# Self attention with stationary values and ScalarE sums; cross-attention weights split inside the first cross batch

## The edit

The values become stationary: for each head one 128-column window of a wider tile, zeros but for the head's high and low value columns, so the four heads of a group are stacked on the output's partitions and the output is born turned. The probabilities move. High and low parts of the output are added by ScalarE (copy) and VectorE (add). The sums of the exponentials come from ScalarE's `accum_out`; VectorE takes reciprocals, TensorE turns them (`R`), and VectorE multiplies. The normalization of the input moves from VectorE to GpSimd. The products no longer alternate with dense ones, and the order of the steps is new. The separate block for the cross weights goes; the weights are split in pieces within the steps before and in the first cross batch, whose inputs are loaded ahead during self attention.

```diff
-BLOCKS1 = [(0, 0, 0), (0, 1, 0), (0, 1, 1), (1, 0, 0), ...
-PE1 = ([("S", 0), ("pO", 0), ("val", 1), ("pO", 1), ("nz", 0), ("nz", 1)] + turns_of(0) + [("pot", 0), ("pot", 1)]
-       + [("S", 1), ("nproj", 0), ("O", 0, 0), ("nproj", 1), ("O", 1, 0)] + turns_of(1) + [("py", 0)]
-       + [("S", 2), ("O", 0, 1), ("nproj", 2), ("O", 1, 1), ("nproj", 3)] + turns_of(2) + [("py", 1)]
-       + [("S", 3), ("O", 0, 2), ("nval", 0), ("O", 1, 2)] + [("nturn", i) for i in range(4)] + turns_of(3))
+BLOCKS1 = [(j, t, a) for j in range(4) for t in range(T) for a in range(t + 1)]
+PE1 = ([("S", 0), ("val", 1), ("nz", 0), ("nz", 1), ("pV", 3), ("pR", 3), ("nproj", 0)] + turns_of(0)
+       + [("S", 1), ("py", 0), ("py", 1), ("V", 0), ("R", 0)] + turns_of(1)
+       + [("S", 2), ("nproj", 1), ("nproj", 2), ("V", 1), ("R", 1)] + turns_of(2)
+       + [("S", 3), ("nturn", 0), ("nproj", 3), ("nturn", 1), ("V", 2), ("R", 2), ("nturn", 2), ("nval", 0), ("nturn", 3)] + turns_of(3))
...
 # ScalarE
-                                last = act.activation(probs[:, j, S_COL[t]], S_ps[:, j, S_COL[t]], ACT.Exp, bias=negmax[:, t, j:j + 1])
+                            last = act.activation(probs[:, j, S_COL[t]], S_ps[:, j, S_COL[t]], ACT.Exp, bias=negmax[:, t, j:j + 1],
+                                                  accum_out=sums[:, g % 2, t, j:j + 1])
+                    elif kind in ("V", "pV"):
...
+                        for i in range(2):
+                            last = act.activation(low_o[high_rows[i], :], ps[high_rows[1 - i], i * L:(i + 1) * L], ACT.Copy)
+                    elif kind in ("ohi", "pohi"):
...
+                        act.activation(oTh[:, g, :], o[g % 2][:, :], ACT.Copy).then_inc(s["o_hi"], 1)
 # VectorE
-                dve.reciprocal(rsum[:, g % 2, t, :], each[:, :, D1])
-                dve.tensor_reduce(osum[:, g % 2, t, :, :], R_ps[ring.bank(step)][:, 0:8 * WIDE] ...
+                        dve.reciprocal(rec[:, g % 2, :, :, :], sums[:, g % 2, :, :].unsqueeze(3).to_broadcast([P, T, 4, D1])).then_inc(s["rec_ready"], 1)
+                            last = dve.tensor_tensor(o[g % 2][h, :], ps[h, i * L:(i + 1) * L], low_o[h, :], ALU.add)
+                        dve.tensor_tensor(o[g % 2][:, :], o[g % 2][:, :], ps[:, 0:L], ALU.mult).then_inc(s["r_dve"], 1)
 # TensorE
-                    if low:
-                        last = pe.matmul(to[:, 0:WIDE], pTl[g % 2][:, block_no, :], v[a][:, h, 0:WIDE], start=False, stop=a == t)
-                    else:
-                        last = pe.matmul(to[:, 0:2 * WIDE - 2], pTh[g % 2][:, block_no, :], v[a][:, h, 0:2 * WIDE - 2], start=a == 0, stop=False)
+            def values(ps, step):
+                for j in range(4):
+                    to = ps[:, j // 2 * L:(j // 2 + 1) * L]
+                    for a in range(T):
+                        blocks = slice(BLOCKS1.index((j, a, a)) if a else BLOCKS1.index((j, 0, 0)), BLOCKS1.index((j, T - 1, a)) + 1)
+                        for n, pT in enumerate((pTh, pTl)):
+                            last = pe.matmul(to[:, a * P:L], v[a][:, g, j * P:(j + 1) * P], pT[g % 2][:, blocks, :],
...
+                            last = pe.transpose(ps[:, t * P:(t + 1) * P], rec[:, g % 2, t, :, :].rearrange("p j d -> p (j d)"), ident[:, :])
 # cross attention
+FIRST_PIECES = {("nx", 3): V_PIECES[0], ("nprj", 0): [piece(0, 1), piece(1, 1)]}
+BODY_PIECES = {("prj", m): [piece(0, m + 1), piece(1, m + 1)] for m in range(1, PAIRS - 1)}
+BODY_PIECES |= {("T", m, 0): [piece(3, m - 1)] if m else V_PIECES[1] for m in range(PAIRS)}
+BODY_PIECES |= {("nprj", 0): [piece(3, PAIRS - 1)]}
+                    if kind == "w":
+                        act.wait_ge(w_in[i], 16)
+                        act.activation(at_piece(wh, step), at_piece(raw, step), ACT.Copy, scale=D2 ** -0.5 if i == 0 else 1.0).then_inc(s["w_hi"], 1)
+                    if kind == "w":
+                        dve.wait_ge(s["w_hi"], SPLITS.index(step) + 1)
...
+                            dve.tensor_tensor(low, whole, high, ALU.subtract).then_inc(s["w_lo"], 1)
-            @block.vector
-            def _(dve):
-                for n in (0, 2, 3, 4):
...
-                        low = dve.tensor_tensor(wl[i][:, tiles, :], where, fp(wh[i][:, tiles, :]), ALU.subtract)
```

More of the change, by code:

```diff
@@ L100 @@
[L100 to L105, removed]
@@ L106, with parts_of @@
-POOL1 = ([("pO", 0), ("pO", 1), ("split", 0), ("split", 1), ("base",), ("nproj", 0), ("nproj", 1), ("O", 0, 0), ("O", 1, 0), ("nstat", 2),
-          ("nproj", 2), ("O", 0, 1), ("O", 1, 1), ("nproj", 3), ("pstat",), ("O", 0, 2), ("O", 1, 2)])
-RING1 = ("nz", "nproj", "nval", "val", "nturn", "pO", "O", "T", "pot", "py")
+def parts_of(g, *js):
+    return [("S", g, j) for j in js]
+PE1 = ([("S", 0), ("val", 1), ("nz", 0), ("nz", 1), ("pV", 3), ("pR", 3), ("nproj", 0)] + turns_of(0)
+       + [("S", 1), ("py", 0), ("py", 1), ("V", 0), ("R", 0)] + turns_of(1)
+       + [("S", 2), ("nproj", 1), ("nproj", 2), ("V", 1), ("R", 1)] + turns_of(2)
+       + [("S", 3), ("nturn", 0), ("nproj", 3), ("nturn", 1), ("V", 2), ("R", 2), ("nturn", 2), ("nval", 0), ("nturn", 3)] + turns_of(3))
@@ new lines @@
+ACT1 = (parts_of(0, 0, 1) + [("nz", 0), ("nz", 1)] + parts_of(0, 2) + [("pV", 3)] + parts_of(0, 3) + [("pohi", 3), ("split", 0)] + turns_of(0)
+        + [("split", 1)] + parts_of(1, 0, 1, 2, 3) + [("V", 0)] + turns_of(1)
+        + [("ohi", 0)] + parts_of(2, 0, 1, 2, 3) + [("V", 1)] + turns_of(2)
+        + [("ohi", 1), ("nturn", 0)] + parts_of(3, 0, 1) + [("nturn", 1)] + parts_of(3, 2) + [("V", 2), ("nturn", 2)] + parts_of(3, 3)
+        + [("ohi", 2), ("nturn", 3)] + turns_of(3))
+POOL1 = [("base",), ("pohi", 3), ("split", 0), ("nproj", 0), ("split", 1), ("nstat", 2), ("ohi", 0), ("nproj", 1), ("pstat",), ("nproj", 2),
+         ("ohi", 1), ("nproj", 3), ("ohi", 2)]
@@ L110 @@
+RING1 = {"nz": 1, "nproj": 1, "nval": 1, "val": 1, "nturn": 1, "pV": 1, "V": 1, "pR": 1, "R": 1, "T": 1, "py": 2}
 RBANKS = 4
 FIRST_PE1 = ([("nz", 0), ("nz", 1)] + [("nproj", i) for i in range(4)] + [("nval", 0)] + [("nturn", i) for i in range(4)])
-FIRST_DVE1 = [("nstat", 0), ("nnorm", 0), ("nz", 0), ("nz", 1), ("nproj", 0), ("nproj", 1), ("nproj", 2), ("nproj", 3), ("nval", 0),
-              ("nstat", 1), ("nnorm", 1)] + [("nturn", i) for i in range(4)]
+FIRST_DVE1 = [("nstat", 0), ("nz", 0), ("nz", 1), ("nproj", 0), ("nproj", 1), ("nproj", 2), ("nproj", 3), ("nval", 0),
+              ("nstat", 1)] + [("nturn", i) for i in range(4)]
@@ L120, in without @@
     return [st for st in order if st[0][0] != letter and (st[0], letter) != ("base", "p")]
-FINISH_PE1 = [("pO", 0), ("pO", 1), ("pot", 0), ("pot", 1), ("py", 0), ("py", 1)]
+FINISH_PE1 = [("pV", 3), ("pR", 3), ("py", 0), ("py", 1)]
 FINISH_DVE1 = FINISH_PE1 + [("pstat",), ("pnorm",)]
-FINISH_ACT1 = [("pot", 0), ("pot", 1)]
-FINISH_POOL1 = [("pO", 0), ("pO", 1), ("base",), ("pstat",)]
+FINISH_ACT1 = [("pV", 3), ("pohi", 3)]
+FINISH_POOL1 = [("base",), ("pohi", 3), ("pstat",)]
 def ring_uses(order):
-    return sum(st[0] in RING1 for st in order)
+    return sum(RING1.get(st[0], 0) for st in order)
 USES_FIRST, USES_0, USES_BODY = ring_uses(FIRST_PE1), ring_uses(without(PE1, "p")), ring_uses(PE1)
@@ L171, in __init__ @@
         self.shift = (self.base if isinstance(b, int) else uses_before(1)) % RBANKS
-        ring = [st for st in order_of(b, PE1, FIRST_PE1, FINISH_PE1) if st[0] in RING1]
-        self.place = {st: n for n, st in enumerate(ring)}
+        self.place, n = {}, 0
+        for st in order_of(b, PE1, FIRST_PE1, FINISH_PE1):
+            if st[0] in RING1:
+                self.place[st] = n
+                n += RING1[st[0]]
     def bank(self, step):
@@ L182, in freed, with self_attention @@
     def freed(self, step):
-        return self.use(step) + RBANKS
+        return self.use(step) + RING1[step[0]] - 1 + RBANKS
 assert USES_BODY % RBANKS == 0
-def self_attention(nc, x, gamma, beta, weights, biases, rope, x1, ahead):
+def self_attention(nc, x, gamma, beta, weights, biases, rope, x1, ident, ahead):
     with ExitStack() as ctx:
@@ L317, in self_attention @@
         qkl = [sb(f"a_qkl{w}", [P, QUADS, L], F32R) for w in range(2)]
-        v = [sb(f"a_v{t}", [P, HEADS, 2 * WIDE], F32R) for t in range(T)]
+        v = [sb(f"a_v{t}", [P, QUADS, 4 * SPAN], F32R) for t in range(T)]
         vfull = [sb(f"a_vfull{t}", [P, D]) for t in range(T)]
@@ L324, in self_attention @@
         probs = sb("a_probs", [P, 4, 3 * P])
+        sums = sb("a_sums", [P, 2, T, 4])
+        rec = sb("a_rec", [P, 2, T, 4, D1])
         pTh = [sb(f"a_pTh{i}", [P, 4 * UNITS1, P], F32R) for i in range(2)]
         pTl = [sb(f"a_pTl{i}", [P, 4 * UNITS1, P], F32R) for i in range(2)]
[L327 to L331, removed]
+        low_o = sb("a_low_o", [P, L])
+        o = [sb(f"a_o{i}", [P, L]) for i in range(2)]
+        oTh, oTl = sb("a_oTh", [P, KT, L], F32R), sb("a_oTl", [P, KT, L], F32R)
         bn = sb("a_bn", [P, 2, T, 6])
```

(197 more changed lines are left out.)

140 lines of the change are left out of this document (48 added, 92 removed).

## What the kernel has to compute

```python
xn = (x - mu) * rsqrt(var + eps) * ln_gamma + ln_beta
q, k = rope(heads(xn @ Wq + bq)), rope(heads(xn @ Wk + bk));  v = heads(xn @ Wv + bv)
scores = einsum('bhid,bhjd->bhij', q, k) / sqrt(32)          # causal mask
out = einsum('bhij,bhjd->bhid', softmax(scores), v)          # -> (B, L, 512)
x = layernorm(x + (x + out @ Wo + bo))
# then cross attention: q = x @ Wq, k = ctx @ Wk, v = ctx @ Wv (512 x 1024), out @ Wo (1024 x 512)
```

## The kernel as it stood

| | |
|---|---|
| time, median of 3 runs | 3594.59 us (3594.42 to 3597.2) |
| the profiled execution | 3593.38 us, span 3591.8 us |
| busy over the span | PE 95%, DVE 50%, ACT 44%, POOL 35% |
| mean granted TensorE clock | 0.98 of full speed |
| 120 to 500 us (self attention, clock 1.00): busy of 380 us | PE 370.00, DVE 262.63, ACT 161.43, POOL 209.25 |
| the same stretch: reductions `a_osum` (8 per batch) | 60, so 7.5 batches |
| 860 to 900 us, four stretches of 10 us: PE busy | 5.42, 0.00, 0.00, 0.44 |
| experts' 128x256 products `e_H` | 3 groups of 2048 |

### One profiled run, no edit

How to read it: one execution, slowest core, us unless ns; L and a number is a source line. 1 busy time by engine, 2 the same in 40 slices (tenths; PEclk the granted TensorE clock), 3 DMA queues, 4 the chain that set the end, 5 groups by cost and what they waited for, 6 DMA issues and landing times. The chain is left out here.

```text
span 3591.8 us, 70923 instructions
## 1 busy us (share of the span) xinstructions
PE 3418.2 (95%) x23991; PEld 3033.9 (84%) x23991; DVE 1805.0 (50%) x3774; ACT 1579.0 (44%) x3695; POOL 1249.3 (35%) x1748
## 2 busy tenths in 40 slices
PE   6999999995999999999999959999999999999998
PEld 5888888885888888888888849989998988988987
DVE  4676666665566666666566542332224343334231
ACT  2444444444556665666566632332224343334331
POOL 3555555552344444444444401121112122121111
PEclk8999999997999999999999979999999999999999
DMA  2010011003100110011011031311114332323321
GB/s 84 24 35 25 27 35 35 29 23 135 42 35 29 41 41 29 35 41 37 33 35 40 19 131 53 136 63 53 53 53 143 127 137 81 109 89 135 104 94 44
DMA packets 97818, 225.76 MB, mean 63 GB/s; under 512 B 7792, under 2 KB 8048, under 8 KB 97776
## 3 DMA queue, kind: packets, MB, share of 16 engines
q1 hardware_dynamic: 83952, 174.89, 13.9%
q0 software_dynamic: 13824, 50.34, 3.9%
HBM read 165.40 MB, written 59.80 MB: 63 GB/s over the span
## 5 line engine op out<-in xcount | busy, mean ns | idle before, releaser
L1577 ACT ACTIVATE e_hf<-e_H,e_b1cur 128x256 f32<-128x256 f32 x512 | 215.0, 472 | 903.6 <-PE e_H L50 903.0
L48 PE MATMUL e_H<-e_xh,e_w1h 128*128 128x256 f32 x2048 | 580.6, 283 | 25.7 <-DVE e_xl L1665 13.0
L1640 DVE TENSOR_TENSOR e_hl<-e_hf,e_hh 128x512 fp32r<-128x512 f32 x256 | 165.5, 688 | 836.4 <-ACT e_hh L1583 836.4
L49 PE MATMUL e_H<-e_xl,e_w1h 128*128 128x256 f32 x2048 | 580.3, 283 | 0.0
L50 PE MATMUL e_H<-e_xh,e_w1l 128*128 128x256 f32 x2048 | 580.2, 283 | 0.0
L48 PEld LDWEIGHTS e_H<-e_xh,e_w1h 128*128 128x128 f32 x2048 | 393.4, 192 | 33.5 <-issue 15.9
L48 PE MATMUL e_Y<-e_w2h,e_hh 128*128 128x512 f32 x1024 | 401.4, 392 | 3.7 <-DVE e_hl L1640 3.2
L49 PE MATMUL e_Y<-e_w2l,e_hh 128*128 128x512 f32 x1024 | 401.0, 392 | 0.0
L50 PE MATMUL e_Y<-e_w2h,e_hl 128*128 128x512 f32 x1024 | 399.3, 390 | 0.0
L49 PEld LDWEIGHTS e_H<-e_xl,e_w1h 128*128 128x128 f32 x2048 | 393.5, 192 | 4.6
L50 PEld LDWEIGHTS e_H<-e_xh,e_w1l 128*128 128x128 f32 x2048 | 393.5, 192 | 0.0
(11 more groups left out here) (216 smaller groups left out, 8549.4 us busy)
## 6 DMA issues: line engine op xcount, KB each, us to landing
e_raw<-in_L_ffn_W_dram SPq DMA_DIRECT2D x64, 1024.0 KB, 7.7
e_xraw<-x2T SPq DMA_DIRECT2D x32, 512.0 KB, 3.3
e_acc<-x POOLq DMA_DIRECT2D x32, 512.0 KB, 4.2
x<-e_acc POOLq DMA_DIRECT2D x32, 512.0 KB, 3.1
out_dram<-e_res POOLq DMA_DIRECT2D x32, 512.0 KB, 3.2
a_xs<-in_x_dram SPq DMA_DIRECT2D x17, 512.0 KB, 3.4
x<-c_acc SPq DMA_DIRECT2D x17, 512.0 KB, 2.8
x2T<-c_outT SPq DMA_DIRECT2D x17, 512.0 KB, 2.9
```

The source lines that it names most:

```text
L48: pe.matmul(out, sh, mh, start=first, stop=False)
L49: pe.matmul(out, sh, ml, start=False, stop=False)
L1577: last = act.activation(hf[j][:, a, :], H_ps[2 * (c % 2) + j][:, a * L:(a + 1) * L], ACT.Gelu, bias=b1cur[:, FT * c + 2 * j + a:FT * c + 2 ...
L1640: dve.tensor_tensor(hl[c % 2][:, 2 * j:2 * j + 2, :], hf[j][:, :, :], fp(hh[c % 2][:, 2 * j:2 * j + 2, :]), ALU.subtract).then_inc(s["h_lo ...
```

## A guess before measuring

The prediction took TensorE to set the pace in self attention. It summed 56 us of removed work, minus 10 given back, plus 16 at the seam, to 62 us, so 3533 us, 8 times in 10 between 3505 and 3570.

## Timing with the edit

The kernel now needs 0.51% less time.

The kernel after takes 3575.38 us (median of 5 runs, 3573.97 to 3580.16) beside 3594.42 us for the kernel before in the same runs: ratio 0.9949, 95% interval 0.9934 to 0.9963. It is 19 us faster; 62 us were forecast.

What follows compares the result with a forecast made beforehand.

Steps and rivals of the forecast that it cites:

- What leaves TensorE, 3.5 us a batch: Self attention: fewer, narrower value products and no output transposes take 3.5 us per batch off TensorE, 56 us in 16 batches.
- The seam, 16 us: Between the attentions: TensorE's 34 us wait for split cross weights shrinks as splits run beside the first batch; 16 us gained.
- the 12 and the 6: Costs kept at the seam: about 12 us for last normalization, store and change of blocks; some 6 for pieces delaying cross attention.
- The other engines ... stay at or under some 70% busy: Self attention: the other engines take on sums, copies and the normalization, yet stay at or under some 70% busy.
- I give back 0.6 us per batch: Self attention: less matmul work between scores and their transposes, about 7.5 us against a softmax chain of 5 to 6; 10 us lost.
- 16 equal batches: Self attention: the saving and the give-back per batch were each counted for all 16 batches, 56 us and 10 us.
- The way to the other side: Self attention: ScalarE's longer exponentials and lost interleaving stall TensorE 1.5 us before every group's transposes, 96 us, giving 3619 us; slower 0.08.

## Afterwards

### Why the prediction was wrong

The whole measured gain, 19 us of 3594, comes from the seam between the two attentions. There TensorE stood still for 34.1 us while a block of its own split the cross weights; with the splits moved into the first cross batch it stands still for 8.3 us. That is shown by a run: the old self attention with only this seam rebuilt takes 3573.4 us, as much as the whole change (3575.4). The rebuilt self attention brings nothing in all, though it takes over 3 us a batch of matmul work away. The largest single reason is VectorE's new reciprocal of 256 elements, 1.75 us four times a batch. With 8 elements and a copy in its place, and nothing else changed, the kernel takes 3551.2 us: 24 us come back. Some 13 us more are lost in the first and the last batch, by the two timelines.

- *What leaves TensorE, 3.5 us a batch*: right. A group's 16 products take 1.88 us (1.9 forecast), and the turned reciprocals 0.25. From the time from batch to batch (50.47 us before, 49.58 after) and the waits of TensorE in it (1.25 and 3.5), matmul work fell by (50.47 - 1.25) - (49.58 - 3.5) = 3.1 us a batch. That still counts short stalls as work: the same products in the kernel with the small reciprocal leave 48.03 - 2.9 = 45.1 us between the waits instead of 46.1, by which the work fell by 4.1.
- *The seam, 16 us*: right in kind and nearly in size. The cross attention starts 25.4 us earlier, its first batch gives 7.1 back, and 1.6 come at the change to the experts: 20 net. 12 us had been kept for the last normalization and the store, and the wait is 8.3; 6 had been allowed for the split weights in the first batch. The prediction names no row for the 12 and the 6.
- *"The other engines ... stay at or under some 70% busy"*: this step failed. The sum had no term for VectorE at all: I counted its new work without a price for the reciprocal, and the only one in the trace of before worked on 4 elements (175 ns). Over 256 elements it takes 1745 ns. VectorE rose from 69% to 79% busy. The new waits of TensorE are many and small, and most of them end with VectorE: 21.6 of 27.0 us between 120 and 500 us. Not all of these are VectorE's lateness: for 12.1 us TensorE waits for the adds of its own value products, before which VectorE itself waits for ScalarE's copy, and these 12.1 us are the same with the small reciprocal.
- *"I give back 0.6 us per batch"*: mis-sized as well, by the same cause for the most part. This was to pay for a new order of steps that leaves less matmul work between scores and their transposes. The waits grew by 2.3 us a batch, so the time from batch to batch fell by 0.89 us and not by 2.9. Of the 2.0 us missing, the small reciprocal returns 1.55 (48.03 us). What holds the rest isn't settled. The natural suspect is those 12.1 us: the third transposes of a group wait for the PSUM bank that the value product still holds. It was removed in one of its two places, and most of the waits moved to another step (3570.9 us, not told apart from 3575.4; with the small reciprocal 3550.5 against 3551.2). With both places changed the kernel took 3597.2 us, since TensorE then waited up to 1.9 us a batch for GpSimd's low parts of the values, and behind such a wait the granted clock stood at 0.50 for 3.4 us. A new wait for GpSimd's turned queries and keys, 5.4 us between 120 and 500 us, was not tested.
- *16 equal batches*: wrong at both ends, about 13 us that the sum didn't have. At the start GpSimd now clears the wide value tiles and normalizes the input, and the first batch has no projection of an earlier batch to fill TensorE. The start, kernel before and then after:

```profile
29.13 1.00 DVE L512 TENSOR_SCALAR a_xs<-a_xs,a_mv,a_rstd 128x512 f32<-128x512 f32 x2 [1.47 <-POOL a_rstd L388]
30.28 1.94 PE L685 MATMUL a_R<-a_ident,a_xs 128*128 128x128 f32 x8 [9.71 <-DVE a_xs L512]
```

```profile
25.95 4.40 POOL L397 MEMSET a_v<- 128x2560 f32 x2 [23.43 <-POOLq L224]
31.68 4.14 POOL L411 TENSOR_SCALAR a_xs<-a_xs,a_mv,a_rstd 128x512 f32<-128x512 f32 x2 [0.22 <-POOL a_rstd L405]
35.97 1.94 PE L686 MATMUL a_R<-ident,a_xs 128*128 128x128 f32 x8 [15.11 <-POOL a_xs L411]
```

  The first transposes start 5.7 us later. The two longest waits of TensorE from 60 to 116 us in the kernel after (first batch):

```profile
PE a_R L645 <- POOL a_v L449: 3.8, 1, 3.8
PE a_R L700 <- POOL a_turned L430: 3.7, 1, 3.7
```

  Behind the first of these waits the granted clock stands at 0.50 from 84.2 to 87.6 us. Before the change TensorE waited 4.3 us in that stretch, after it 12.6. The second batch's scores (their mask product) come at 115.2 us instead of 105.5, 9.7 us late; fourteen batches gain 0.89 us each, 12.5 us; from the last batch's scores to the end of self attention 3 us are lost. 9.7 + 3 - 12.5 is about zero, as the two timelines show: self attention ends at 865 us in both. That the ends would be cheaper with the clearing and the first normalization on VectorE was not tried.

The range of 3505 to 3570 us missed by 5 us. The way to the other side that the prediction named was 1.5 us of stall before every group's transposes, from ScalarE's longer exponentials and the lost interleaving, 6 us a batch. It came only in a small part: the transposes of the probabilities wait 12.1 us in 380, 0.8 us twice a batch, and for VectorE's adds. ScalarE's added sums take 52.9 us of its time in that stretch, and no wait of TensorE there names ScalarE.

### What to carry to other kernels

When TensorE is the bound and its work is cut by several per cent, an engine that stands between its matmuls can take the gain away, even if it is busy only 79% of the time: price every new instruction of that engine from rows with the same element count, above all operations such as the reciprocal whose price per element isn't that of an add (1745 ns for 256 elements a row, beside 420 for an add). Divide the few numbers first and spread them afterwards. Sum the first and the last batch by themselves, since they lack the work that hides latency in the others. When a step is moved forward, look for what it needs: here a value product moved ahead of GpSimd's part cost 22 us.

### What the runs showed of the hardware

The reciprocal's time grows with its elements: 194 ns for 8 a row, 1745 ns for 256, (1745 - 194) / 248 = 6.3 ns an element, while a copy of 256 took 290 ns. The Trainium skill (VectorE: DVE Perf Modes, "First, the fixed hardware budget") says that the reciprocal is an iterative divide. No run here shows how it is worked out, and the page gives no time.

That copy had more than one duration. Timeline of GpSimd and VectorE, two places of the kernel with the small reciprocal and the third group's value product moved:

```profile
316.89 0.29 DVE L563 COPY a_rec<-a_rec 128x256 f32<-128x256 f32 x1
316.90 0.88 POOL L450 TENSOR_TENSOR a_v<-a_vfull,a_v 128x256 fp32r<-128x256 f32 x1
...
351.88 2.37 POOL L458 TENSOR_TENSOR a_acc<-a_acc,a_bias 128x1024 f32<-128x1024 f32 x1 [0.47 <-DMA a_acc<-in_x_dram]
352.94 1.46 DVE L563 COPY a_rec<-a_rec 128x256 f32<-128x256 f32 x1
```

The first begins together with an instruction of GpSimd, which then shows 0.88 us beside a mean of 0.74 in the kernel after. The second begins while GpSimd works on another tile of SBUF and ends 0.15 us after it: 352.94 + 1.46 = 354.40 against 351.88 + 2.37 = 354.25. With the small reciprocal alone the mean of the copies is 739 ns, so that 32 of them take 23.6 us where 32 x 0.29 = 9.3 would do; part of what the small reciprocal saved went there. The Trainium skill (SBUF — State Buffer, "Who interferes with whom") says that a VectorE copy or tensor-scalar in a mode with two ports and a GpSimd instruction shut each other out for the whole instruction; this trace agrees, with 0.29 us against 1.46, though it doesn't show the mode. So work that is moved from VectorE to GpSimd can cost VectorE time.

TensorE's clock fell after single waits. With the value products of the second and third group moved, 1.84 us without a matmul (334.6 to 336.45 us) were followed by a granted clock of 0.50, the level of 1.2 GHz, from 337.2 to 340.6 us. In the kernel after, 3.79 us in the first batch were followed by 0.50 from 84.2 to 87.6 us, while between 120 and 500 us, where no wait was longer than 0.8 us, the clock stayed at 1.00.
